# Two neighbours swapped twice in TensorE's written-out order, and one reciprocal a step later

## The chip, the cores and the metric

The kernel runs on one core of a Trainium2 chip. The metric is the device time of one execution in microseconds (us); lower is better. The engines are named as the profile names them: PE is TensorE's matmul, DVE VectorE, ACT ScalarE, POOL GpSimd, and SP the queue that issues the DMAs.

## The reference

Four layers in a row over 32 images of 128 channels and 1024 positions, all in fp32:

```python
x = L0(x)   # whitening over groups of 4 channels, statistics over all images, then a 4x4 mix
x = L1(x)   # layer norm over channels, W_in -> (xi, z), causal conv of 4 taps, silu,
            # W_x -> (dt, B, C); delta = softplus(W_dt dt + b_dt)
            # h_t = h_t-1 * exp(delta_t A) + delta_t u_t B_t ;  y_t = sum_n h_t C_t   (16 states, 256 channels)
            # out = W_out (y + D xc) silu(z) + x
x = L2(x)   # q, k, v; softmax(q^T k) over 1024 positions; out = gamma * (v attn^T) + x
x = L3(x)   # theta, phi; softmax(theta^T phi / sqrt(128)); f = conv_w (attn g); batch norm over all images; + x
```

## The kernel before

A short part at the start gathers L0's statistics; L0 itself is then folded into the weights of L1. The long middle part works through the images one by one, and a short part at the end applies the batch norm of L3, whose statistics are complete only then.

In the middle part each image is cut into two halves of 512 columns, and a half is worked through in 16 steps (variable `r`, 0 to 15; `k` counts both halves, 0 to 31). One step handles one pair of states of 128 channels: DVE multiplies (line 484) and scans (line 488) each state of the pair, ACT makes the decays `da` one step ahead (line 680), POOL multiplies the states with C and adds them (lines 300, 306, 310), and PE adds POOL's sums up in `psY` (`add`). This recurrence of image b is the frame, and three other strands are laid between its steps:

- the attention of image b-1: L2 in the first half (m = 0), L3 in the second (m = 1), each as 8 tiles of 128 queries. A tile passes from PE (`energy`, four matmuls into `psE`) to DVE (`row_max`, line 513, the negative row maximum `nm`), to ACT (`numer`, line 726, the exponential `p` with its row sum), back to PE (`turn`, eight transposes into `psT`), to ACT (`turned_out`, line 690, the copy `pt`) and to PE (`weigh0`, `weigh1`, values times `pt` into `psA`). There is one `psE`, so the energies of a tile wait until the exponential of the tile before it is done.
- two tiles form a pair. Its two row sums are inverted by DVE (`normalise`, line 504), and `weigh1` of that pair uses the inverses.
- the front of the half that the recurrence will need next: centre, variance, conv (`inner0`, `inner1`), `gates` (z), `rows` (W_x: the rows B, C and dt, into `psA`), `steps` (W_dt times dt, into `psT`). `rows` waits for ACT's silu of `xc` (line 649); ACT copies its result to `rows_out` (line 657); `steps` waits for that copy, for the silu of z, and for the `pt` copies of tiles 0 and 1, since it writes `psT` too; ACT then reads `psT` with Abs and Relu (lines 662, 664).

Each engine runs its instructions in the order in which the code issues them; semaphores hold back an instruction until its operands are there. DVE, ACT and POOL walk through the steps in plain loops, with tables that say at which step a tile's work stands. `TILE_AT = [7, 8, 10, 11, 13, 14, 16, 17]` gives the step of each tile's energies, row maximum and exponential, `TURN_AT` that of its transposes, `RECIP_AT` that of the four reciprocals, which DVE issues between the two scans of their step. Numbers above 15 fall into the next half. PE follows `ORDER`, a list of 16 strings, one for a step; the words of a string are issued from left to right. The first half and the second half use the same list. The first image has no attention beside it, so the steps that concern this change come together in 31 first halves and 30 second halves.

Of the kernel before, what the change touches and what calls it, by code (L numbers as in the profile page):

```python
# [30 lines left out]
def build(nc, x, w0, b0, ln_w, ln_b, w_in, conv_w, conv_b, w_x, w_dt, b_dt, a_log, dp, w_out,  # L31
# [6 lines left out]
    with ctx:  # L38
# [191 lines left out]
        TILE_AT = [7, 8, 10, 11, 13, 14, 16, 17]  # L230
        TILE_STEP = {16 * m + TILE_AT[t]: (m, t) for m in range(2) for t in range(TILES)}
        TURN_AT = [8, 10, 12, 12, 14, 15, 17, 18]
        RECIP_AT = [10, 12, 15, 18]
        WEIGH_AT = [(11, 12), (14, 15), (17, 18), (19, 19)]
        ATTEND_AT = [13, 16, 18, 20]

# [3 lines left out]
        def groups_at(table, o):  # L240
            return [(m, g) for m in range(2) for g in range(TILES // GT) if table[g] + 16 * m == o]
# [13 lines left out]
        with nc.Block() as block:  # L255
# [77 lines left out]
            def _(dve):  # L333
# [163 lines left out]
                def normalise(a, o):  # L497

                    for m, gq in groups_at(RECIP_AT, o):
                        i = NG // 2 * m + gq  # L500
# [311 lines left out]
            def _(pe):  # L812
# [214 lines left out]
                def project_values(a, m):  # L1027
# [15 lines left out]
                    "project_values add inner1",  # L1043
                    "energy add",
                    "energy turn add skip0",
                    "gates add rows",
                    "energy turn add",
                    "energy steps add weigh0",
                    "turn weigh1 turn_more skip1 add",
                    "energy add",  # L1050
                    "energy turn weigh0 add",
# [222 lines left out]
```

## Time and profile before

| | |
|---|---|
| time, median of 3 runs | 5767.16 us (5764.43 to 5773.0) |
| time of the profiled execution | 5769.15 us |
| its span on the core | 5767.4 us |
| busy over the span: PE, DVE, ACT, POOL | 81%, 88%, 64%, 82% |
| mean granted clock of PE | 0.946 |

The span runs from the first instruction to the last; the profiled execution's own time is 1.75 us above it. Shares are of the whole span, with the start and the end of the program, in which DVE and POOL have little to do. A granted clock of 1.0 is PE's 2.4 GHz, 0.5 is 1.2 GHz.

### The profile page before, as it was taken

How to read it: one execution, taken by the hardware profiler on the slowest of the kernel's cores; microseconds unless marked ns; L12 is line 12 of the kernel's file. 1: busy time of each engine (PE TensorE's matmuls, PEld its weight loads, DVE VectorE, ACT ScalarE, POOL GpSimd, SP SyncE). 2: the span in 40 equal slices, each digit the busy share in tenths (PEclk: the TensorE clock that was granted, in tenths of full speed). 3: DMA queues.
4: the chain of work that ended last, by engine and by line, in shares of the span. 5: the costliest groups of instructions: out<-in, count | busy, mean ns of one | idle time of the engine just before them, and what ended most of it. 6: DMA issues, size and time to landing. Idle time of an engine off the chain costs nothing.

```text
span 5767.4 us, 61917 instructions
## 1 busy us (share of the span) xinstructions
PE 4678.8 (81%) x17331; PEld 2709.8 (47%) x17331; DVE 5074.8 (88%) x5978; ACT 3719.5 (64%) x6077; POOL 4708.2 (82%) x3342
## 2 busy tenths in 40 slices
PE   6568888888888888888888888888888888888771
PEld 6134454445445444544454454445444544544451
DVE  4699999999999999999999999999999999999933
ACT  3466666667666766666666667666666766666633
POOL 0698888898888889888988888888889888888810
PEclk9689999999999999999999999999999999999995
DMA  4465555555655555555655555655555555555527
GB/s 129 181 225 220 216 202 217 220 219 207 220 220 216 207 218 219 211 211 220 223 205 214 221 218 208 220 219 201 215 219 219 207 220 220 219 203 220 213 82 295
DMA packets 199100, 1216.87 MB, mean 211 GB/s; under 512 B 27881, under 2 KB 28657, under 8 KB 67697
## 3 DMA queue, kind: packets, MB, share of 16 engines
q1 hardware_dynamic: 194416, 1196.26, 56.1%
q10 hardware_dynamic: 4352, 16.78, 0.7%
q8 instruction: 136, 2.23, 0.2%
q14 instruction: 196, 1.60, 0.1%
HBM read 1158.43 MB, written 54.53 MB: 210 GB/s over the span
## 4 chain that ended last, share of the span: by engine, by line
PE 42%; DVE 25%; issue 15%; ACT 10%; POOL 6%; DMA 1%; DVEq 0%; SPq 0%; POOLq 0%; ACTq 0%
PE psA L814 14%; PE psE L814 13%; DVE psD L484 9%; DVE hs L488 8%; PE psT L814 6%; PE psT L987 4%; DVE nm L513 4%; ACT p L726 4%; POOL pa L300 3%; PE psY L814 3%; ACT da L680 2%; ACT L649 1%; ACT pt L690 1%; DVE psU L477 1%; POOL pa L306 1%
## 5 line engine op out<-in xcount | busy, mean ns | idle before, releaser
L300 POOL TENSOR_TENSOR pa<-hs,rows_all 128x1024 f32<-128x1024 f32 x1024 | 2411.4, 2355 | 530.6 <-DVE hs L488 529.6
L680 ACT ACTIVATE da<-delta,neg_a 128x512 f32<-128x512 f32 x2048 | 1380.2, 717 | 290.4 <-DVE hs L488 278.3
L484 DVE TENSOR_TENSOR psD<-rows_all,psU 128x512 f32<-128x512 f32 x2048 | 1415.1, 691 | 84.5 <-POOL hlast L304 6.2
L488 DVE TENSOR_TENSOR_SCAN hs<-da,hlast,psD 128x512 f32<-128x512 f32 x1024 | 1310.9, 1280 | 36.3
L306 POOL TENSOR_TENSOR pa<-pa 128x512 f32<-128x512 f32 x1024 | 1299.5, 1269 | 40.1
L488 DVE TENSOR_TENSOR_SCAN hs<-da,psD 128x512 f32<-128x512 f32 x1024 | 1249.5, 1220 | 35.2
L814 PE MATMUL psA<-pt,va 128*128 128x256 f32 x4096 | 947.4, 379 | 1.0 <-DVE x L531 0.6
L726 ACT ACTIVATE p<-psE,nm 128x1024 f32<-128x1024 f32 x512 | 571.2, 1116 | 493.4 <-DVE nm L513 493.4
L814 PEld LDWEIGHTS psA<-pt,va 128*128 128x128 f32 x4096 | 763.2, 190 | 178.8 <-issue 91.5
L513 DVE TENSOR_REDUCE nm<-psE 128x1 f32<-128x1024 f32 x512 | 618.7, 1208 | 216.5 <-PE psE L814 216.1
L690 ACT ACTIVATE pt<-psT 128x512 f32<-128x512 f32 x1024 | 559.0, 596 | 373.1 <-PE psT L987 361.6
L814 PE MATMUL psE<-ka,x 128*128 128x512 f32 x1024 | 558.7, 672 | 293.0 <-ACT p L726 292.9
L814 PE MATMUL psE<-ka,qa 128*128 128x512 f32 x1024 | 515.8, 627 | 241.4 <-ACT p L726 241.4
L310 POOL TENSOR_TENSOR pa<-pa 128x512 f32<-128x512 f32 x512 | 650.9, 1271 | 40.2
L987 PEld LDWEIGHTS psT<-ident,p 128*128 128x128 f32 x4096 | 501.9, 149 | 288.5 <-issue 177.8
L987 PE MATMUL psT<-ident,p 128*128 128x128 f32 x4096 | 569.0, 285 | 78.9 <-ACT p L726 78.2
L814 PE MATMUL psY<-pa,ident 128*128 128x512 f32 x1024 | 544.5, 614 | 66.6 <-POOL pa L310 66.6
L814 PEld LDWEIGHTS psE<-ka,x 128*128 128x128 f32 x1024 | 190.1, 201 | 576.0 <-ACT p L726 381.1
L814 PEld LDWEIGHTS psE<-ka,qa 128*128 128x128 f32 x1024 | 187.8, 197 | 552.0 <-ACT p L726 328.6
L286 POOL TENSOR_TENSOR delta<-delta,sp_l 128x512 f32<-128x512 f32 x128 | 162.8, 1272 | 179.5 <-ACT sp_l L671 179.5
L814 PE MATMUL psA<-xc,w_x_t 128*40 128x512 f32 x256 | 174.1, 818 | 154.4 <-ACT xc L649 154.4
L814 PEld LDWEIGHTS psY<-pa,ident 128*128 128x128 f32 x1024 | 177.9, 195 | 250.8 <-issue 169.3
(186 smaller groups left out, 5121.6 us busy)
## 6 DMA issues: line engine op xcount, KB each, us to landing
rows_all<-bc_scratch SPq DMA_DIRECT2D x1024, 1024.0 KB, 4.7
xin<-x SPq DMA_DIRECT2D x40, 512.0 KB, 7.7
xres<-x SPq DMA_DIRECT2D x64, 256.0 KB, 6.2
x_scratch<-x SPq DMA_DIRECT2D x32, 512.0 KB, 4.3
f_scratch<-fa SPq DMA_DIRECT2D x32, 512.0 KB, 6.8
xres<-x SPq DMA_DIRECT2D x8, 512.0 KB, 3.7
x1g<-x SPq DMA_DIRECT2D x8, 512.0 KB, 3.6
fa<-x SPq DMA_DIRECT2D x8, 512.0 KB, 3.6
```

What stands on the lines that cost most here:

```text
L286: pool.tensor_tensor(delta[:, h, cols(fc)], delta[:, h, cols(fc)], sp_l[:, h, :], ALU.add).then_inc(S["delta_ok"], 1)
L300: pool.tensor_tensor(pa[:, k % PROD, :, :], hs[:, sl, :, :], rows_all[:, slot, 2:4, :], ALU.mult).then_inc(S["prod"], 1)
L306: pool.tensor_tensor(pa[:, k % PROD, 0, :], pa[:, k % PROD, 0, :], pa[:, k % PROD, 1, :], ALU.add).then_inc(S["pair"], 1)
L310: pool.tensor_tensor(pa[:, k % PROD, 0, :], pa[:, (k - 1) % PROD, 0, :], pa[:, k % PROD, 0, :], ALU.add).then_inc(S["quad"], 1)
L484: dve.tensor_tensor(psD[:, :], rows_all[:, slot, j, :], psU[:, :], ALU.mult).then_inc(S["dbu_ok"], 1)
L488: dve.tensor_tensor_scan(hs[:, sl, j, :], da[:, sl, j, :], psD[:, :], hlast[:, h, n_:n_ + 1] if ch else 0.0, ALU.mult, ALU.add).then_inc(S ...
L513: dve.tensor_reduce(nm[:, i % 2:i % 2 + 1], flat(psE), AX, ALU.max, negate=True).then_inc(S["nm_ok"], 1)
L680: act.activation(da[:, k % 2, j, :], delta[:, h, cols(ch)], ACT.Exp, scale=neg_a[:, h, 2 * q + j:2 * q + j + 1]).then_inc(S["da_ok"], 1)
L690: act.activation(pt[:, i // GT % 2, 4 * q:4 * q + 4, 128 * (t % GT):128 * (t % GT) + 128], psT[:, q, :].rearrange("p (j i) -> p j i", j=4) ...
L726: act.activation(p[:, i % 2, :], flat(psE), ACT.Exp, bias=nm[:, i % 2:i % 2 + 1], accum_out=rsum[:, i % (2 * GT):i % (2 * GT) + 1]).then_i ...
L814: return pe.matmul(dst, lhsT, rhs, start=start, stop=stop)
L987: last = pe.transpose(psT[:, q, 128 * j:128 * j + 128], p[:, i % 2, (4 * q + j) * 128:(4 * q + j + 1) * 128], ident[:, :])
```

## The change

In `ORDER`, step 9 no longer ends with `rows`; that now stands in step 10 behind that step's `energy` (tile 2). In step 11 `steps` moves in front of `energy` (tile 3). In `RECIP_AT` the second pair's reciprocal moves from step 12 to step 13.

```diff
-        RECIP_AT = [10, 12, 15, 18]
+        RECIP_AT = [10, 13, 15, 18]
...
                     "energy turn add skip0",
-                    "gates add rows",
-                    "energy turn add",
-                    "energy steps add weigh0",
+                    "gates add",
+                    "energy rows turn add",
+                    "steps energy add weigh0",
                     "turn weigh1 turn_more skip1 add",
```

On PE, in a first half, the piece from step 9 to step 11 now reads as follows (`psA<-xc,w_x_t` is `rows`, `psE<-ka,qa` the energies of tile 2 and then of tile 3, `psT<-ident,p` the transposes of tile 1, `psT<-rows_out,w_dt_t` is `steps`, `psY` the running sum of the states):

```order
 L814 MATMUL psT<-xn,w_in_t 128x512 x2
 L814 MATMUL psY<-pa,ident 128x512
-L814 MATMUL psA<-xc,w_x_t 40x512 x2
-L814 MATMUL psE<-ka,qa 128x512 x2
-L987 MATMUL psT<-ident,p 128x128 x8
-L814 MATMUL psE<-ka,qa 128x512 x2
-L814 MATMUL psT<-rows_out,w_dt_t 128x512 x2
+L814 MATMUL psE<-ka,qa 128x512 x2
+L814 MATMUL psA<-xc,w_x_t 40x512 x2
+L987 MATMUL psT<-ident,p 128x128 x8
+L814 MATMUL psT<-rows_out,w_dt_t 128x512 x2
+L814 MATMUL psE<-ka,qa 128x512 x2
```

Tile 2's energies now stand ahead of `rows`, and the two dt matmuls stand between tile 1's transposes and tile 3's energies. The second halves have the same piece with the other queries.

On DVE, before, steps 11 to 13 of a first half, from tile 3's row maximum (`nm<-psE`) on; the scans are the rows of line 488:

```order
L513 TENSOR_REDUCE nm<-psE 128x1
L484 TENSOR_TENSOR psD<-rows_all,psU 128x512
L488 SCALAR_TENSOR_TENSOR hs<-da,psD 128x512
L504 RECIPROCAL rinv<-rsum 128x2
L484 TENSOR_TENSOR psD<-rows_all,psU 128x512
L488 SCALAR_TENSOR_TENSOR hs<-da,psD 128x512
L484 TENSOR_TENSOR psD<-rows_all,psU 128x512
```

And now the same place:

```order
L513 TENSOR_REDUCE nm<-psE 128x1
L484 TENSOR_TENSOR psD<-rows_all,psU 128x512
L488 SCALAR_TENSOR_TENSOR hs<-da,psD 128x512
L484 TENSOR_TENSOR psD<-rows_all,psU 128x512
L488 SCALAR_TENSOR_TENSOR hs<-da,psD 128x512
L484 TENSOR_TENSOR psD<-rows_all,psU 128x512
L488 SCALAR_TENSOR_TENSOR hs<-da,psD 128x512
L504 RECIPROCAL rinv<-rsum 128x2
```

The reciprocal stands three scans behind the row maximum, where it stood one scan behind it. ACT, POOL and SP issue what they issued before, in the same order.

## Rows read from the trace of the kernel before

**Rows 1.** Waits of DVE in the middle part: total us, times, longest us.
```profile
DVE nm L513 <- PE psE L814: 136.9, 151, 3.4
DVE rinv L504 <- ACT p L726: 69.5, 60, 1.3
```

**Rows 2.** Busy time of PE, PEld, DVE, ACT, POOL in that stretch, clock, DMA.
```profile
334.00:5339.00 5005.00, 4238.76 (x15415) 2429.28 (x15416) 4636.33 (x5332) 3398.73 (x5598) 4414.21 (x3123) 0.97 0.58 215
```

**Rows 3.** Timeline of DVE, a first half: start us, us, instruction, [idle before <-releaser].
```profile
2890.23 1.23 DVE L513 TENSOR_REDUCE nm<-psE 128x1 f32<-128x1024 f32 x1 [1.97 <-PE psE L814]
...
2895.21 1.20 DVE L513 TENSOR_REDUCE nm<-psE 128x1 f32<-128x1024 f32 x1
...
2899.52 0.17 DVE L504 RECIPROCAL rinv<-rsum 128x2 f32<-128x2 f32 x1 [1.25 <-ACT p L726]
...
2906.11 1.23 DVE L513 TENSOR_REDUCE nm<-psE 128x1 f32<-128x1024 f32 x1 [0.51 <-PE psE L814]
```

**Rows 4.** Timeline of PE, the same half (each fp32 matmul is two).
```profile
2884.81 3.47 PE L814 MATMUL psA<-xc,w_x_t 128*40 128x512 f32 x4 [2.93 <-ACT xc L649]
2888.21 1.98 PE L814 MATMUL psE<-ka,qa 128*128 128x512 f32 x4
2890.03 1.04 PE L987 MATMUL psT<-ident,p 128*128 128x128 f32 x8
2892.90 1.98 PE L814 MATMUL psE<-ka,qa 128*128 128x512 f32 x4 [1.83 <-ACT p L726]
2894.81 1.98 PE L814 MATMUL psT<-rows_out,w_dt_t 8*128 8x512 f32 x4
...
2904.19 1.88 PE L814 MATMUL psE<-ka,qa 128*128 128x512 f32 x4
```

**Rows 5.** Timeline of ACT, the same half.
```profile
2879.87 1.11 ACT L726 ACTIVATE p<-psE,nm 128x1024 f32<-128x1024 f32 x1 [0.88 <-DVE nm L513]
...
2883.60 1.15 ACT L649 ACTIVATE xc<-xc 128x512 f32<-128x512 f32 x2
...
2888.46 0.57 ACT L657 ACTIVATE rows_out<-psA 40x512 f32<-40x512 f32 x1
2890.66 1.08 ACT L690 ACTIVATE pt<-psT 128x512 f32<-128x512 f32 x2 [1.63 <-PE psT L987]
...
2895.97 0.69 ACT L662 ACTIVATE sp_e<-psT,cvec 128x512 f32<-128x512 f32 x1 [1.91 <-PE psT L814]
```

**Rows 6.** Timeline of POOL, the same half: the product of step 11.
```profile
2895.37 2.35 POOL L300 TENSOR_TENSOR pa<-hs,rows_all 128x1024 f32<-128x1024 f32 x1 [2.92 <-DVE hs L488]
```

**Rows 7.** Timeline of DVE, a second half.
```profile
2973.17 1.23 DVE L513 TENSOR_REDUCE nm<-psE 128x1 f32<-128x1024 f32 x1 [0.58 <-PE psE L814]
...
2978.28 1.20 DVE L513 TENSOR_REDUCE nm<-psE 128x1 f32<-128x1024 f32 x1
...
2982.46 0.17 DVE L504 RECIPROCAL rinv<-rsum 128x2 f32<-128x2 f32 x1 [1.07 <-ACT p L726]
...
2989.05 1.22 DVE L513 TENSOR_REDUCE nm<-psE 128x1 f32<-128x1024 f32 x1 [0.32 <-PE psE L814]
```

**Rows 8.** Timeline of PE, the same second half.
```profile
2969.31 1.91 PE L814 MATMUL psA<-xc,w_x_t 128*40 128x512 f32 x4 [1.93 <-ACT xc L649]
...
2972.97 1.04 PE L987 MATMUL psT<-ident,p 128*128 128x128 f32 x8
2975.84 1.98 PE L814 MATMUL psE<-ka,x 128*128 128x512 f32 x4 [1.83 <-ACT p L726]
```

**Rows 9.** Timeline of ACT, the same second half.
```profile
2973.61 1.08 ACT L690 ACTIVATE pt<-psT 128x512 f32<-128x512 f32 x2
2974.58 1.12 ACT L726 ACTIVATE p<-psE,nm 128x1024 f32<-128x1024 f32 x1
```

**Rows 10.** Timeline of PE, tile 7's energies, first and last of the slow ones.
```profile
672.01 3.11 PE L814 MATMUL psE<-ka,x 128*128 128x512 f32 x4 [2.08 <-ACT p L726]
...
5344.61 2.87 PE L814 MATMUL psE<-ka,x 128*128 128x512 f32 x4 [2.08 <-ACT p L726]
```

## Prediction

> **What bounds the kernel now.** I read the busy times of the middle part first, then DVE's waits there, then the timelines of one first half and of the second half behind it.
>
> In the middle part DVE is busy for 4636 of 5005 us (93%), POOL for 4414 (88%), PE and ACT for less [rows 2]. DVE is the engine that the others follow: the product of step 11 on POOL stood 2.92 us idle until DVE's scan released it [rows 6]. So the time falls where DVE stops waiting, as long as nothing else becomes late. DVE has two sizeable waits there: 136.9 us for energies in `psE`, in front of row maxima, and 69.5 us in front of reciprocals, for ACT's exponential [rows 1].
>
> The timeline of a first half shows where they lie. Tile 2's row maximum waits 1.97 us, the second pair's reciprocal 1.25, tile 4's row maximum 0.51; tile 3's does not wait [rows 3]. In the second half the same three waits are 0.58, 1.07 and 0.32 [rows 7]. Over 31 first and 30 second halves the row maxima of this pattern make 31 x 2.48 + 30 x 0.90 = 104 us of the 136.9. The other 33 are tile 0, which the change leaves alone, and nine halves in which tile 2 waits longer than its neighbours do, up to the 3.4 us of [rows 1]; I put the excess of these nine at 17 us.
>
> PE shows the cause of the first wait: it stood idle for 2.93 us, from 2881.88 to 2884.81, with `rows` at the head of its queue waiting for ACT's silu, and tile 2's energies came behind that [rows 4]. The cause of the second: the dt matmuls came behind tile 3's energies, ACT waited 1.91 us for them with its Abs [rows 5], and tile 3's exponential stands behind Abs and Relu on ACT.
>
> **The change, part by part.** No instruction is added or removed, no DMA moves; SP and POOL keep their queues. Three edits, worked through in the first half of the rows.
>
> *Tile 2's energies ahead of `rows`.* They need tile 1's exponential, which began on ACT at 2879.87 [rows 5]. From the start of an exponential to the energies that it releases take 1.26 us (2974.58 to 2975.84 [rows 8, 9]), so they may start at 2881.13; PE is free at 2881.88. They end at 2881.88 + 1.98 = 2883.86 instead of 2890.19, and DVE, which arrives at 2890.23 - 1.97 = 2888.26, does not wait: 1.97 us ahead. `rows` starts at 2884.81 as before, since its silu ends at 2883.60 + 1.15 = 2884.75. The cover is what is left of the hole, 0.95 us; were it gone, ACT's `rows_out` copy would be late one for one. In the second half energies put at 2969.31 - 1.93 = 2967.38 end at 2969.36, 0.05 us into `rows`; the cover there is used up, but the 0.05 us cost nothing, since the copies `pt` that follow on ACT start at 2973.61 [rows 9], more than 2 us behind the end of `rows`.
>
> *The dt matmuls ahead of tile 3's energies.* They wait for tile 1's `pt` copies. These follow `rows_out` on ACT: 2888.46 + 0.57 + 1.08 and a tenth for the hand-over, so 2890.2 at the latest instead of 2891.74 [rows 5]. Tile 2's exponential follows 0.97 us behind the start of those copies [rows 9], at 2890.07, and would release the energies at 2891.33. But now the dt matmuls have PE from 2890.2 to 2892.1 (1.91 apart, 2892.90 to 2894.81 being the same spacing [rows 4]); this is what is queued behind their wait: tile 3's energies, then everything else of PE. The energies run from 2892.1 to 2894.1. DVE arrives at 2895.21 - 1.97 = 2893.24 and waits 0.86 us, a new wait; it is then 1.1 us ahead of before. Abs and Relu find their input at once, and tile 3's exponential starts behind its row maximum, at about 2895.3, not at 2898.2.
>
> *The reciprocal.* It is ready about 1.26 us later, at 2896.6. Where it stood DVE would now arrive at 2897.2, so the wait of 1.25 us is gone already by the second edit; the third costs and gains nothing here (0.08 us of the instruction move a step on). It would be worth up to 1.25 only if the exponential were late again. DVE is now 1.1 + 1.25 = 2.35 ahead. The inverses are used by a `weigh1` three PE steps later, so that nobody waits for them.
>
> *Tile 4.* Before, PE worked without a hole from 2892.90 to 2904.19 + 1.88 = 2906.07, 13.17 us, and DVE waited 0.51 at its end. The same work now starts at 2890.2 and ends at 2903.4; DVE arrives at 2903.33. So the first half gains 2.7 us.
>
> In the second half ACT, not PE, sets the `pt` copies: they stay at 2973.61 to 2974.69 [rows 9]. The dt matmuls run to 2976.6, tile 3's energies to 2978.6 instead of 2977.8, and its row maximum starts at 2978.65, 0.37 us later than before; the reciprocal's 1.07 us are saved, and tile 4's 0.32 mostly: 0.9 us.
>
> The sum without the clock: 31 x 2.7 + 30 x 0.9 + 17 = 128 us.
>
> *PE's clock.* The swap takes work out from between tile 1's transposes and the next matmuls. Behind transposes that now end at 2887.7 (`rows` at 1.91 us [rows 8], then 1.04) PE idles until 2890.2, and in the second half from 2972.2 to 2974.7: a hole of 2.5 us in both, where it was 1.83 us. Holes of this kernel show what follows. Behind 1.83 us the energies always ran at 1.98 us [rows 4, 8], which is 2.4 GHz. Behind the 2.93 us before `rows` (all 29 of images 2 to 30) the matmuls fell to 1.2 GHz, 3.47 us instead of 1.91 [rows 4, 8]. Behind 2.08 us, before tile 7's energies, 19 of 60 fell; the first and the last are in [rows 10], with 3.11 and 2.87 us. The new hole stands between 2.08 and 2.93, that is, between 0.32 and 1 of the halves; I take one half in two. A fall delays tile 3's energies by up to 3.47 - 1.91 = 1.56 us, and DVE with them: about 1.5 us. 61 x 0.5 x 1.5 = 46 us. The 2.93 us hole and its fall are gone from the first halves; that is in the 2.7 already.
>
> [...]
>
> 128 - 46 = 82 us. Against the profiled execution's 5769.15 us that is 5687; it lies 2 us above the median of the runs, so I predict **5685 us**.
>
> **The rivals.**
>
> *The clock stays up.* For it: 41 of the 60 holes of 2.08 us did not fall. Against it: all of 2.93 us did. Then 128 us are kept: 5639.
>
> *The clock falls in nearly every half.* For it: 2.5 us is closer to the holes that always fell than to 1.83. 128 - 61 x 1.5 = 36: 5731.
>
> *The gain goes elsewhere.* POOL, 88% busy, might hold DVE by its products, or the new wait for tile 3 might be as long as the old ones. Against it: POOL has 591 us of idle time in the middle part [rows 2] and stood idle in just this stretch [rows 6]. 5767, no change.
>
> *Slower, by the clock.* If the fall behind the new hole is followed by another before tile 4's energies, each half pays 3.0 us: 61 x 3.0 = 183 against 128, so 55 slower, 5822. It decides from 128 / (61 x 1.5) = 1.4 falls in this stretch of each half. Against it: behind the new hole PE has 13.17 us of work without a hole [rows 4].
>
> **How the numbers follow.** Some halves fall, 5685: 0.52, with a range of its own of 5660 to 5710 (one half in five to four in five). Clock up: 0.16. Nearly every half: 0.18. No change: 0.07. Slower: 0.07. A measurement of this kernel can tell about 0.2%, 12 us. The first three are faster, together 0.86. The range reaches from the second case to the third with some room, 5640 to 5740.
>
> **What the profile after would show.** Tile 2's row maximum without a wait; tile 3's with about 0.9 us, and about 2.4 where the clock fell; no wait before the reciprocal; `rows` at 1.91 us in first halves; a hole of about 2.5 us in front of the dt matmuls, and 1.2 GHz behind some of them; ACT's Abs without its 1.91 us. I am wrong if the hole is not there or shorter than 2 us, if tile 3's wait is far above 1 us at 2.4 GHz, or if DVE begins to wait for POOL.

## Result and profile after

The changed kernel takes 5752.82 us (median of 10; 5747.78 to 5758.38) beside 5766.28 for the kernel before on the same chip (median of 10): a ratio of 0.9975, 95% interval 0.9965 to 0.9985. It is faster, by 13 us where 82 were forecast, and lies outside the stated range of 5640 to 5740. The profiled execution took 5758.38 us with a span of 5756.6; the mean granted clock of TensorE fell from 0.946 to 0.929.

DVE's waits in the middle part (columns as in [rows 1]):

```profile
DVE nm L513 <- PE psE L814: 193.1, 121, 5.0
DVE fa L535 <- ACT rb L736: 20.4, 22, 1.0
DVE psA L528 <- ACT rb L736: 13.7, 25, 0.9
```

The table by windows for the same stretch (columns as in [rows 2]; the granted clock is third from the right):

```profile
334.00:5332.00 4998.00, 4318.95 (x15416) 2480.61 (x15415) 4621.74 (x5332) 3393.57 (x5598) 4411.63 (x3123) 0.95 0.59 216
```

The 69.5 us in front of the reciprocals are gone, as forecast. The waits for energies rose from 136.9 to 193.1. The two small ones belong to the ends of the two attentions; before the change line 528 had 0.7 us and line 535 this:

```profile
DVE fa L535 <- ACT rb L736: 15.2, 17, 1.0
```

Added up, DVE waits as long as before: 222 us then, 227 now. DVE's timeline in the first half that answers to [rows 3] shows where:

```profile
2886.65 1.20 DVE L513 TENSOR_REDUCE nm<-psE 128x1 f32<-128x1024 f32 x1
...
2894.18 1.23 DVE L513 TENSOR_REDUCE nm<-psE 128x1 f32<-128x1024 f32 x1 [2.49 <-PE psE L814]
...
2901.24 0.14 DVE L504 RECIPROCAL rinv<-rsum 128x2 f32<-128x2 f32 x1
...
2903.26 1.22 DVE L513 TENSOR_REDUCE nm<-psE 128x1 f32<-128x1024 f32 x1
```

Tile 2, the reciprocal and tile 4 wait no more; tile 3 waits 2.49 us, where it waited for nothing. PE's timeline of the same half (answers to [rows 4]):

```profile
2883.29 1.91 PE L814 MATMUL psA<-xc,w_x_t 128*40 128x512 f32 x4 [1.21 <-ACT xc L649]
2885.13 1.09 PE L987 MATMUL psT<-ident,p 128*128 128x128 f32 x8
2888.62 2.05 PE L814 MATMUL psT<-rows_out,w_dt_t 8*128 8x512 f32 x4 [2.40 <-ACT pt L690]
2890.60 3.54 PE L814 MATMUL psE<-ka,qa 128*128 128x512 f32 x4
```

Two stretches of it in the table by windows:

```profile
2889.00:2891.00 2.00, 2.00 (x5) 0.77 (x4) 1.93 (x3) 2.00 (x5) 1.95 (x3) 0.84 0.41 66
2891.00:2894.00 3.00, 3.00 (x5) 1.14 (x5) 0.69 (x1) 2.09 (x4) 2.23 (x1) 0.54 0.81 326
```

`rows` runs at 2.4 GHz (1.91 us), the new hole is there (2.40 us), and then the odd thing: here the clock does not fall in the hole but while PE runs the dt matmuls, without a pause; tile 3's energies take 3.54 us. A fall begins in this place in all 61 halves: in 37 of them during the dt matmuls, in 23 during tile 3's energies behind them, in one in the hole.

### The profile page after: what moved, and what is told of

Same layout as the page of the kernel before. It is cut to its first block, busy times and chain, and to the rows that moved or that the text cites. A ratio compares the mean times of both kernels' runs of the same rounds, so it can differ in the third digit from the quotient of the medians.

```text
span 5756.6 us, 61917 instructions
## 1 busy us (share of the span) xinstructions
PE 4756.3 (83%) x17331; PEld 2758.9 (48%) x17331; DVE 5060.5 (88%) x5978; ACT 3713.5 (65%) x6077; POOL 4706.1 (82%) x3342
## 4 chain that ended last, share of the span: by engine, by line
PE 34%; DVE 29%; issue 14%; ACT 12%; POOL 8%; DMA 1%; DVEq 1%; SPq 0%; POOLq 0%; ACTq 0%
DVE hs L488 12%; PE psE L814 12%; DVE psD L484 11%; PE psA L814 10%; PE psT L814 6%; POOL pa L300 5%; DVE nm L513 3%; PE psT L987 3%; ACT da L680 3%; ACT p L726 3%; PE psY L814 2%; DVE psU L477 1%; POOL pa L306 1%; ACT L649 1%; ACT L751 1%
## 5 line engine op out<-in xcount | busy, mean ns | idle before, releaser
L814 PE MATMUL psE<-ka,x 128*128 128x512 f32 x1024 | 587.6, 703 | 206.3 <-ACT p L726 206.2
L814 PE MATMUL psE<-ka,qa 128*128 128x512 f32 x1024 | 588.2, 704 | 184.5 <-ACT p L726 184.5
L814 PE MATMUL psY<-pa,ident 128*128 128x512 f32 x1024 | 563.3, 634 | 66.8 <-POOL pa L310 66.8
L814 PEld LDWEIGHTS psE<-ka,x 128*128 128x128 f32 x1024 | 203.3, 213 | 515.6 <-ACT p L726 293.1
L814 PEld LDWEIGHTS psE<-ka,qa 128*128 128x128 f32 x1024 | 204.9, 211 | 500.0 <-ACT p L726 271.7
L814 PEld LDWEIGHTS psY<-pa,ident 128*128 128x128 f32 x1024 | 199.0, 211 | 264.7 <-issue 183.3
L814 PE MATMUL psT<-rows_out,w_dt_t 8*128 8x512 f32 x256 | 144.7, 688 | 148.9 <-ACT pt L690 146.2
```

The costliest lines, as they stand in the source:

```text
L814: return pe.matmul(dst, lhsT, rhs, start=start, stop=stop)
```

## Experiments

The first theory, called the clock theory in the expectations, takes the prediction's working as right and puts the lost gain down to the clock: it falls behind the new hole, in every half. Each diff is against the kernel before unless another kernel is named. Where the contraction is widened two lines are added near the top, so that line 814 of the tables is 816 there, 513 is 515, 649 is 651. "Falls" are halves, of 61, in which PE's granted clock drops between the end of tile 1's transposes and the end of the dt matmuls and tile 3's energies.

| kernel | ratio to before | 95% interval | falls in step 11 |
|---|---|---|---|
| changed kernel | 0.9975 | 0.9965 to 0.9985 | 61 |
| `order_alone` | 0.9974 | 0.9963 to 0.9984 | 61 |
| `recip_alone` | 0.9999 | 0.9990 to 1.0008 | 0 |
| `dt_first_alone` | 1.0003 | 0.9994 to 1.0012 | 28 |
| `rows_behind_alone` | 1.0247 | 1.0226 to 1.0268 | 46 |
| `fill_two` | 0.987 | 0.9855 to 0.9885 | 47 |
| `before_full_rows` | 0.9935 | 0.9921 to 0.9948 | 0 |
| `dt_first_full_rows` | 0.9828 | 0.9815 to 0.9842 | 0 |
| `after_full_rows` | 0.9736 | 0.9723 to 0.975 | 39 |
| `thin_fill_full_rows` | 0.9747 | 0.9734 to 0.9761 | 38 |
| `skip_fill_full_rows` | 0.9697 | 0.9683 to 0.971 | 0 |
| `fill_two_full_rows` | 0.9691 | 0.9678 to 0.9704 | 0 |

### The three edits one by one

`order_alone`, the changed kernel without its third edit:

```diff
-        RECIP_AT = [10, 13, 15, 18]
+        RECIP_AT = [10, 12, 15, 18]
```

> The two swaps in TensorE's order, with the second pair's reciprocal left at step 12. Clock theory: the reciprocal's move does nothing once the dt matmuls stand in front, so this is the changed kernel within 0.1%: ratio to before 0.997 to 0.999, reciprocals without a wait. Rival, that the moved reciprocal carries what was gained: its 1.1 us per half comes back as a wait, 61 x 1.1 = 67 us, and the ratio is about 1.009.

0.9974 beside the changed kernel's 0.9975: the reciprocal's move does nothing beside the swaps, and the reciprocals at step 12 do not wait.

`recip_alone`, the third edit and nothing else:

```diff
-        RECIP_AT = [10, 12, 15, 18]
+        RECIP_AT = [10, 13, 15, 18]
```

> The reciprocal alone moved to step 13, TensorE's order as before. Clock theory: the 69 us in front of the reciprocals go, but tile 4's energies come at the end of 13.2 us of matmuls without a hole, so the wait moves to tile 4's row maximum: ratio 0.998 to 1.001. Rival, that the reciprocal is worth its wait: 5766 - 60 = 5706, ratio 0.990.

0.9999. The wait moved, as the first theory said; DVE's timeline in a first half of this kernel:

```profile
2903.41 0.14 DVE L504 RECIPROCAL rinv<-rsum 128x2 f32<-128x2 f32 x1
...
2907.27 1.23 DVE L513 TENSOR_REDUCE nm<-psE 128x1 f32<-128x1024 f32 x1 [1.79 <-PE psE L814]
```

The 1.25 us in front of the reciprocal became 1.79 instead of 0.51 in front of tile 4.

`dt_first_alone`:

```diff
-                    "energy steps add weigh0",
+                    "steps energy add weigh0",
```

> Only the dt matmuls in front of tile 3's energies; rows stays ahead of tile 2's energies, the reciprocal at step 12. Clock theory: tile 2's energies stay between rows and the transposes, the hole in front of the dt matmuls is only 0.8 us, and the clock does not fall there; the reciprocal's wait goes, tile 3's new wait is 0.4 us: 31 x 1.1 + 30 x 0.9 = 61 us, so about 5705, ratio 0.989. Rival, that the dt matmuls in front of tile 3's energies are themselves what cost the gain: no gain, ratio 0.997 to 1.003.

1.0003, on the rival's side, so the clock theory in its first form missed. First halves did gain about as worked out (their waits for tiles 2 to 4 and the reciprocal fell by 1.26 us a half), but in 27 of the 30 second halves, and in one first half, the clock fell although the hole in front of the dt matmuls was only 0.83 us; PE's timeline in one of them:

```profile
2978.56 1.95 PE L814 MATMUL psT<-rows_out,w_dt_t 8*128 8x512 f32 x4 [0.83 <-ACT pt L690]
2980.44 2.95 PE L814 MATMUL psE<-ka,x 128*128 128x512 f32 x4
```

DVE's row behind it:

```profile
2983.43 1.22 DVE L513 TENSOR_REDUCE nm<-psE 128x1 f32<-128x1024 f32 x1 [1.35 <-PE psE L814]
```

Again the falls begin during the dt matmuls (11 halves) or the energies behind them (17). In the kernel before, the clock stayed up behind 1.83 us at this place, in all halves.

`rows_behind_alone`:

```diff
-                    "gates add rows",
-                    "energy turn add",
+                    "gates add",
+                    "energy rows turn add",
```

> Only rows put behind tile 2's energies; the dt matmuls stay behind tile 3's energies and the reciprocal at step 12. Clock theory: tile 2's wait goes, but the hole between the transposes and tile 3's energies is 3.6 us, the energies run at 1.2 GHz in every half, tile 3 waits about 1.8 us and the reciprocal still waits 1.1 to 1.3: first halves gain 0.2, second halves lose 1.3 us, so ratio 1.002 to 1.008. Rival, that this edit carries the gain by itself: 31 x 2.0 + 30 x 0.6 = 80 us, ratio 0.986.

1.0247, slower by some 143 us, several times what was expected, with falls in 46 halves where all were expected. The size was off because a fall here lasts; PE's timeline in one half:

```profile
2960.12 2.66 PE L814 MATMUL psE<-ka,qa 128*128 128x512 f32 x4 [3.40 <-ACT p L726]
2962.71 3.78 PE L814 MATMUL psT<-rows_out,w_dt_t 8*128 8x512 f32 x4
```

The table by windows for 6 us of it:

```profile
2961.00:2967.00 6.00, 6.00 (x8) 1.85 (x7) 4.23 (x4) 2.04 (x4) 5.11 (x5) 0.52 0.72 251
```

DVE's timeline behind it:

```profile
2968.92 0.17 DVE L504 RECIPROCAL rinv<-rsum 128x2 f32<-128x2 f32 x1 [3.02 <-ACT p L726]
...
2978.32 1.23 DVE L513 TENSOR_REDUCE nm<-psE 128x1 f32<-128x1024 f32 x1 [3.32 <-PE psE L814]
```

PE is busy for the whole 6 us of that stretch at 1.2 GHz, with the dt matmuls in the middle; the reciprocal then waits 3.02 us and tile 4 3.32. That these long falls come from the dt matmuls was not tried by itself. In the other 15 halves the clock stayed up behind a hole of the same length; PE's timeline in one of them:

```profile
826.15 1.98 PE L814 MATMUL psE<-ka,x 128*128 128x512 f32 x4 [3.40 <-ACT p L726]
```

So the length of the hole alone does not decide whether the clock falls.

### The hole and the thin matmuls

`fill_two`, the changed kernel with the hole filled:

```diff
-                    "energy rows turn add",
+                    "energy rows turn fill add",
...
+                                    elif what == "fill":
+                                        if scan and att and front_of:
+                                            wait(pe, "g_ok", b, NH * c + 1)
+                                            for _ in range(2):
+                                                mm(psY[:, :], ident[:, :], w_in_t[:, :])
```

> The changed kernel with two more 128x512 matmuls (2 us) in the hole behind tile 1's transposes, written into psY between two of its sums, where the next sum overwrites them; the result is not changed. Clock theory: TensorE stays at 2.4 GHz, the dt matmuls take 1.98 us, tile 3's wait falls from 2.6 to 0.9 us in all 61 halves: about 5650, ratio 0.978 to 0.984. Rival, that the order itself or another engine takes the gain back: the wait for tile 3 stays above 2 us or moves on, ratio 0.995 to 1.000.

0.987, between the two stated ranges: 60 us faster than the changed kernel, but 47 halves still fall, with a hole of 0.68 us and PE busy on both sides of it (PE's timeline in one):

```profile
2851.59 1.95 PE L814 MATMUL psT<-rows_out,w_dt_t 8*128 8x512 f32 x4 [0.68 <-ACT pt L690]
2853.47 3.68 PE L814 MATMUL psE<-ka,qa 128*128 128x512 f32 x4
```

What the falls in step 11 share so far is the dt matmuls. They contract over 8 rows of the array's 128 (`8*128` in the row), unlike any other matmul of the middle part. Second theory, called the thin matmul in the expectations: the falls come from hole and 8-row matmuls together, 2.4 + 2.0 us in the changed kernel, as if the hole went on through them. The next edit widens them to 128 rows with zeros, so that the result and the count of matmuls stay (two lines that go with it, the copy into the first rows of `rows_out` and a wait of the weight's DMA for the zeros, are left out here):

```diff
-        rows_out = sb("rows_out", [BCR + DR, CH])
+        rows_out = sb("rows_out", [128, CH])
...
+                link(pool.memset(rows_out[:, :], 0.0))
+                link(pool.memset(w_dt_t[:, :], 0.0))
...
-                            mm(psT[:, h, :], w_dt_t[BCR:BCR + DR, C * h:C * h + C], rows_out[BCR:BCR + DR, :]
+                            mm(psT[:, h, :], w_dt_t[:, C * h:C * h + C], rows_out[:, :]
```

> The changed kernel, with the dt matmuls widened from 8 to all 128 rows of the contraction by zeros; they take as long and give the same result. Theory of the thin matmul: the 8-row matmuls leave the clock as if TensorE idled, so that before them stand 2.4 us of hole and behind it 2.0 us more of the same; with 128 rows only the hole of 2.4 us is left and a part of the halves no longer falls: ratio 0.980 to 0.993. Rival, the hole alone decides: all 61 halves fall as before, ratio 0.997 to 0.998.

> Only the dt matmuls in front of tile 3's energies, widened to 128 rows. Thin matmul: with 8 rows the hole of 0.8 us and the 2.0 us behind it let the clock fall; with 128 rows it stays, and the gain that was expected of this edit alone comes: about 61 us, 5705, ratio 0.987 to 0.992. Rival, that the dt matmuls' place costs the gain whatever the clock: ratio 0.999 to 1.001 as with 8 rows.

> Hole filled with two matmuls and the dt matmuls widened to 128 rows. Thin matmul: nothing is left there that lets the clock fall, tile 3's wait goes to 0.9 us in every half, 128 us less the part of it that other waits take back: about 5650, ratio 0.977 to 0.983. Rival, the hole alone: as with the filled hole, ratio 0.986 to 0.988.

All three came out on the second theory's side and beyond the ratios stated for it: 0.9736, 0.9828 and 0.9691. Falls in step 11: 39 where 61 were, 0 where 28 were, 0 where 47 were. PE's timeline in a second half of `fill_two_full_rows`:

```profile
2888.41 1.88 PE L816 MATMUL psY<-w_in_t,ident 128*128 128x512 f32 x4
2890.97 1.95 PE L816 MATMUL psT<-rows_out,w_dt_t 128*128 128x512 f32 x4 [0.68 <-ACT pt L692]
2892.76 1.88 PE L816 MATMUL psE<-ka,x 128*128 128x512 f32 x4
```

DVE's row behind it:

```profile
2894.67 1.23 DVE L515 TENSOR_REDUCE nm<-psE 128x1 f32<-128x1024 f32 x1 [0.26 <-PE psE L816]
```

Is the widening a gain by itself?

> The kernel before, with the dt matmuls widened to 128 rows and nothing else. Thin matmul: there the 8-row matmuls stand between tile 3's energies and other full matmuls, and the clock did not fall at that place, so nothing changes: ratio 0.998 to 1.002. Rival, that the widening is a gain of its own, whatever the order: ratio 0.976 to 0.985, as in the changed orders.

0.9935, between the two: 38 us, with no fall in step 11 before or after. Something else is in it. In the kernel before the dt matmuls began at 2894.81 [rows 4] and the next row at 2896.72, 1.91 us. Here, by PE's timeline in the half that answers to it:

```profile
2873.21 1.88 PE L816 MATMUL psT<-rows_out,w_dt_t 128*128 128x512 f32 x4
2874.93 1.02 PE L816 MATMUL psY<-pa,ident 128*128 128x512 f32 x2
```

1.72 us: the 8-row form is 0.19 us slower, and DVE's waits for the reciprocal and for tile 4 each shrink by 0.2 us in this half, by 28 us over all halves. I count 38 us of each widened kernel's gain as this; that the sum is the same in the changed order is an assumption. Against this control, `dt_first_full_rows` is 0.9828 / 0.9935 = 0.989, 62 us, where 61 were expected of that edit; `fill_two_full_rows` is 0.9754, 141 us. The control ran on another chip; by the medians as they stand the two gains are 51 and 127 us.

The last control separates the clock from the time that a matmul takes: the fillers of `fill_two_full_rows` narrowed to 8 rows.

```diff
-                                                mm(psY[:, :], ident[:, :], w_in_t[:, :])
+                                                mm(psY[:, :], ident[0:8, :], w_in_t[0:8, :])
```

> The filled hole with 128-row dt matmuls once more, but the two filling matmuls use 8 of the 128 rows; they write into psY between two of its sums, where the next sum overwrites them. Thin matmul: TensorE is as busy in the profile as with 128-row fillers, but the clock treats them as a hole, so the ratio is that without a filler, 0.972 to 0.976, and tile 3's wait averages 1.5 us. Rival, that any matmul in the hole keeps the clock up: 0.968 to 0.970 and a wait of 0.5 us, as with the 128-row fillers.

0.9747, 38 falls: as `after_full_rows` without any filler (0.9736, 39), not as with the wide ones (0.9691, 0). PE's timeline of the same place in a second half:

```profile
2898.08 1.98 PE L816 MATMUL psY<-w_in_t,ident 8*128 8x512 f32 x4
2900.55 3.48 PE L816 MATMUL psT<-rows_out,w_dt_t 128*128 128x512 f32 x4 [0.49 <-ACT pt L692]
2903.82 2.10 PE L816 MATMUL psE<-ka,x 128*128 128x512 f32 x4
```

DVE's row behind it:

```profile
2905.96 1.23 DVE L515 TENSOR_REDUCE nm<-psE 128x1 f32<-128x1024 f32 x1 [1.96 <-PE psE L816]
```

The table by windows for 4 us of it:

```profile
2900.00:2904.00 4.00, 3.51 (x6) 1.49 (x6) 3.89 (x5) 3.87 (x7) 2.92 (x2) 0.60 0.46 145
```

The same stretch of `fill_two_full_rows`, from half a microsecond ahead of the dt matmuls:

```profile
2890.50:2894.50 4.00, 3.54 (x9) 1.65 (x10) 3.80 (x4) 4.00 (x8) 2.84 (x3) 1.00 0.33 137
```

PE is as busy in both (3.51 and 3.54 us of 4). Behind fillers of 8 rows the mean granted clock is 0.60, behind fillers of 128 rows 1.00.

### A filler that is work

`skip_fill_full_rows` is `after_full_rows` with the second skip term in the hole; there it starts the sum in `psY` (the flags for that are left out here):

```diff
-                    "energy rows turn add",
+                    "energy rows turn skip1 add",
...
-                    "turn weigh1 turn_more skip1 add",
+                    "turn weigh1 turn_more add",
```

> The changed kernel with 128-row dt matmuls, and with the second skip term (D xc, one 128x512 matmul of 1.0 us) moved from step 12 into the hole behind tile 1's transposes, where it starts the sum in psY instead of joining it. Thin matmul: the hole shrinks to 1.4 us, which never let the clock fall, and step 12 is 1 us shorter: 5640 to 5660, ratio 0.977 to 0.982. Rival, the hole alone or another bound: 5690 to 5750, ratio 0.987 to 0.997.

0.9697, 5603 us, beyond the stated 0.977 to 0.982: the same as with two matmuls of waste and far ahead of both kernels. The hole is 1.54 us. Other falls remain (96 in the middle part, none in step 11).

## Why the prediction was wrong

What came as forecast, with the numbers: tile 2's row maximum without a wait; no wait at the reciprocals, and the third edit worth nothing (`order_alone`); `rows` at 1.91 us; Abs and Relu without their wait; the hole, forecast at 2.5 us and measured at 2.40; and the price of a fall in first halves. Summed over the 31 first halves, the waits of tiles 2 to 4 and of the reciprocal fell from 119.7 to 80.6 us, 1.26 us a half, where 2.7 - 1.5 = 1.2 was worked out. The 128 us without the clock fit what `fill_two_full_rows` gains against its control, 141 us by the ratios and 127 by the medians.

The step that failed is the share of halves in which the clock falls: "I take one half in two", read off holes of 2.08 and 2.93 us. All 61 fell, so the term of 46 us should have been 92. The prediction looked only at the length of the hole, and not at what stands behind it, matmuls of 8 rows. With 128 rows in their place and the same hole 39 of 61 fall; with the hole filled as well, none, where 47 fell with 8 rows. In the kernel before this could not be seen, since there the thin matmuls followed tile 3's energies directly.

Nor does the length alone give the share, with 128 rows either: those 39 are 12 of 31 first halves and 27 of 30 second halves. The kernel before had shown as much: of its holes of 2.08 us, which the prediction put together as 19 of 60, 1 of 30 saw a fall in L2's attention and 18 of 30 in L3's. So "one half in two" came near the 39 by luck. What else sets the share stays open.

The rival "the clock falls in nearly every half" had the count of falls, though for the hole's length alone, and gave 5731; 5753 was measured. Its sizes were off in second halves. There 30 x (0.9 - 1.5) = -18 us and the excess of 17 us give a loss of 1 us; their waits for tiles 2 to 4 and the reciprocal rose instead by 23.6 us, from 73.0 to 96.6. Tile 3's row maximum waits 2.1 to 3.4 us in each of them, and tile 4's still waits 12.9 us in all, where its 0.32 us a half were forecast mostly to go. Line 528 waits 13 us more. Why the second halves pay more than worked out was not tried.

So the waits of all halves together cancel, 222 us before and 227 now. Of the rivals it is "the gain goes elsewhere" that names this: the new wait for tile 3 as long as the old ones, at 5767. Over the 61 halves tile 3 waits 159 us, where tile 2 and the reciprocal had 167. The clock is why: in `fill_two_full_rows`, without falls in step 11, tile 3's wait is 0.26 us in the half shown above. The 13 us of the result do not come from the waits that the change was made for. DVE's busy time in the middle part is 14.6 us less, 4621.74 in the table by windows after the change for 4636.33 [rows 2], and one multiply, `xn` (line 468), makes that up. Its group in the kernel before:

```profile
L468 DVE TENSOR_TENSOR xn<-xcen,rstd 128x512 f32<-128x512 f32 x60 | 78.6, 1310 | 0.0
```

And in the changed kernel:

```profile
L468 DVE TENSOR_TENSOR xn<-xcen,rstd 128x512 f32<-128x512 f32 x60 | 62.3, 1038 | 0.0
```

16 us less, with the same work: luck, as far as the forecast goes, since nothing in it dealt with this multiply. That the time went there is read from the busy times and was not tried by an experiment of its own; how it can is told below.

## What to carry to other kernels

Before a swap makes a hole on TensorE, look at what runs on both sides of it. In this kernel the clock fell in more halves when matmuls that contract over 8 rows stood beside the hole than when they had 128, so reckon with such matmuls and the hole together. Widening them with zero rows cost no TensorE time here and was worth 0.65% by itself and 2.4% behind the hole. A wait that vanishes is no gain until the next wait on the same engine is priced; add up all waits of the bounding engine after a change, and its busy time too.

## What the runs showed of the hardware

Matmuls of 128x512 with 8 rows of contraction ran no faster than with 128 (1.91 us against 1.72 for the dt matmuls). TensorE's granted clock fell during them and behind them in 47 and 28 of 61 halves, at holes of 0.68 and 0.83 us, where it stayed at 2.4 GHz in all 61 when they had 128 rows.

DVE's `xn` multiply reads two operands in SBUF. Its time follows POOL. DVE's timeline in the kernel before:

```profile
2935.88 1.66 DVE L468 TENSOR_TENSOR xn<-xcen,rstd 128x512 f32<-128x512 f32 x1
```

POOL's at the same time:

```profile
2935.72 1.27 POOL L306 TENSOR_TENSOR pa<-pa 128x512 f32<-128x512 f32 x1
```

It ends 0.55 us after the POOL instruction that ran when it started, 2937.54 against 2936.99. In 119 of the 120 of both kernels' middle parts that distance is 0.54 to 0.56 us, so the multiply takes from 0.67 to 1.66 us, once in each kernel 2.47, by chance of its place. It goes the other way when the two start together. In `recip_alone` seven of the 60 multiplies start 0.02 us behind POOL's; DVE's timeline at one of them:

```profile
2854.03 0.67 DVE L468 TENSOR_TENSOR xn<-xcen,rstd 128x512 f32<-128x512 f32 x1
```

POOL's at the same time:

```profile
2854.01 1.82 POOL L306 TENSOR_TENSOR pa<-pa 128x512 f32<-128x512 f32 x1
```

There the multiply takes 0.67 us, and POOL's instruction 1.82 in place of 1.27. The Trainium skill (GPSIMD Engine Reference, Key points) says that GpSimd shares its SBUF interfaces with VectorE, with contention for DVE instructions with two SBUF inputs. The trace agrees, by the 0.55 us and the 1.82 us above.
